# Building the one-hot matrix block by block in a graph kernel: seven scalar comparisons in place of one broadcast comparison

**Profile.** The page is one execution under the profiler, slowest core; times in us unless marked ns, Lnnn a source line. Parts: engine busy times, 40 slices in busy tenths (PEclk is TensorE's granted clock), DMA queues, the critical chain, the costliest instruction groups (busy, mean ns, idle before and its releaser), DMA issues. The chain is left out here.

```text
span 5865.7 us, 110305 instructions
## 1 busy us (share of the span) xinstructions
PE 5129.1 (87%) x24194; PEld 3596.2 (61%) x24194; DVE 4824.4 (82%) x14485; ACT 2054.5 (35%) x6836; POOL 1684.9 (29%) x1602
## 2 busy tenths in 40 slices
PE   0189979999979999987888887999999959999999
PEld 0056657777757777764555554555555536667766
DVE  7667759999978999986877876777777769999998
ACT  0067745555545555541111102222222212222222
POOL 0100024444424444425454530000000024334442
PEclk9999979999989999998999998999999979999999
DMA  0056645454534545536677764555555447777775
GB/s 18 15 191 210 210 141 158 156 161 156 156 122 138 157 155 162 157 115 192 211 217 221 214 187 151 177 177 177 177 177 177 164 167 253 250 239 256 249 249 183
DMA packets 927974, 1032.28 MB, mean 176 GB/s; under 512 B 77344, under 2 KB 845256, under 8 KB 927824
## 3 DMA queue, kind: packets, MB, share of 16 engines
q1 hardware_dynamic: 839504, 898.82, 47.1%
q0 software_dynamic: 88320, 131.95, 7.5%
HBM read 743.14 MB, written 418.35 MB: 198 GB/s over the span
## 5 line engine op out<-in xcount | busy, mean ns | idle before, releaser
L855 POOL DMA_INDIRECT gat_rows<-table,gat_place x784 | 811.0, 1034 | 1501.4 <-DVE gat_place L900 659.2
L1652 PE MATMUL qkv_product<-w_qkv,qkv_hidden_t 128*128 128x256 f32 (+1 forms) x3136 | 1081.6, 488 | 0.0
L1722 POOL DMA_INDIRECT dot_rows<-kv_table,dot_place x392 | 424.5, 1083 | 1891.9 <-issue 1382.2
L1051 PE MATMUL gat_p_next<-kept_w_gat,gat_mean_t 128*128 128x280 f32 x3136 | 881.8, 404 | 0.0
L1652 PEld LDWEIGHTS qkv_product<-w_qkv,qkv_hidden_t 128*128 128x128 f32 x3136 | 566.7, 191 | 231.7 <-issue 188.3
L1051 PEld LDWEIGHTS gat_p_next<-kept_w_gat,gat_mean_t 128*128 128x128 f32 x3136 | 578.3, 191 | 150.7 <-DVE gat_mean_t L944 41.0
L1542 DVE TENSOR_TENSOR qkv_rows<-qkv_product,b_qkv_row 128x256 f32<-128x256 f32 (+1 forms) x784 | 399.9, 552 | 275.2 <-PE qkv_product L1652 272.6
L1180 POOL DMA_INDIRECT gat_rows<-table,gat_place x392 | 425.3, 1085 | 484.9 <-DVE gat_x_rows L1267 314.4
L1033 PE MATMUL gat_p_sum<-gat_rows,gat_onehot 128*128 128x264 f32 x1568 | 505.0, 404 | 20.5 <-DVE gat_rows L921 3.6
L1105 ACT ACTIVATE gat_mean_t<-gat_p_mean,kept_b_col 128x128 f32<-128x128 f32 x1568 | 494.4, 372 | 47.5 <-PE gat_p_mean L1042 41.0
L1114 ACT COPY gat_out_rows<-gat_p_next 128x264 f32<-128x264 f32 x784 | 296.5, 378 | 608.4 <-PE gat_p_next L1051 608.4
(11 more groups left out here) (260 smaller groups left out, 9719.4 us busy)
## 6 DMA issues: line engine op xcount, KB each, us to landing
gat_rows<-table SPq DMA_DIRECT2D x168, 896.0 KB, 5.3
table<-gat_out_rows SPq DMA_DIRECT2D x112, 924.0 KB, 4.3
kv_table<-qkv_rows SPq DMA_DIRECT2D x56, 1792.0 KB, 9.4
table<-first_rows SPq DMA_DIRECT2D x56, 924.0 KB, 4.2
q_table<-qkv_rows SPq DMA_DIRECT2D x56, 924.0 KB, 4.3
dot_q_rows<-q_table SPq DMA_DIRECT2D x56, 924.0 KB
x<-gat_x_rows SPq DMA_DIRECT2D x56, 896.0 KB, 5.0
dot_rows<-kv_table SPq DMA_DIRECT2D x56, 896.0 KB, 9.6
```

The source lines that it names most:

```text
L855: pool.indirect_dma_start(rows[:, a.s, b, 0, :], None, table_in, bass.IndirectOffsetOnAxis(place[:, a.s, b:b + 1], 0), bounds_check=N - 1, ...
L1051: last = nc.tensor.matmul(p_next[q][:, 0:WCOLS], mean_t[:, ring(a, b), c, :], k.w_gat[:, layer + 1, c, :], start=(c == 0), stop=(c == 1))
L1652: last = nc.tensor.matmul(product[m][out][:, 0:cols], hidden_t[:, r, c, :], w[:, c, :], start=(c == 0), stop=(c == 1))
L1722: pool.indirect_dma_start(rows[:, a.s, b, 0:KV], None, kv_table, bass.IndirectOffsetOnAxis(place[:, a.s, b:b + 1], 0), bounds_check=N - 1, ...
```

**Timings so far.**

| what | us |
|---|---|
| median of three runs (5862.34 to 5873.54) | 5872.57 |
| the profiled execution's own time | 5867.43 |
| its span in the trace | 5865.7 |
| TensorE busy over the span | 5129.1 (87%) |
| VectorE busy over the span | 4824.4 (82%) |

**Reference program.**

```python
def _gat_layer(x, W, al, ar, b, src, dst, apply_act):
    h = (x @ W).reshape(N_NODES, HEADS, HEAD_DIM)
    e = leaky_relu(einsum(h, al)[src] + einsum(h, ar)[dst], 0.2)
    m = segment_max(e, dst);  ex = exp(e - m[dst])
    a = ex / segment_sum(ex, dst)[dst]
    out = segment_sum(h[src] * a[:, :, None], dst) + b
    return leaky_relu(out, 0.01) if apply_act else out

h = relu(layernorm(x));  x = x + gat(gat(gat(h)))
h = relu(layernorm(x))
q, k, v = (h @ Wq.T + bq) * scaling, h @ Wk.T + bk, h @ Wv.T + bv
s = einsum("edh,edh->eh", q[row], k[col])         # softmax over the edges of a row
x = x + segment_sum(attn * v[col], row) @ Wo.T + bo
```

**Change tried.** The comparison of the node numbers with the local node of each edge is split into one operation per block. It compares the row of 128 node numbers with one number per partition, instead of broadcasting both sides to 7 x 128. The operation stands in each block's turn of the loop, in the place where the whole batch's stood at block 4. The transposes wait for the blocks that they read.

```diff
-    def make(self, dve, a):
-        node = self.graph.local[:, bass.ds(a.i * BATCH, BATCH)]
-        dve.tensor_tensor(self.rows[:, a.s],
-                          self.k.iota_f[:, 0:P].unsqueeze(1).to_broadcast([P, BATCH, P]),
-                          node.unsqueeze(2).to_broadcast([P, BATCH, P]), ALU.is_equal).then_inc(self.made, 1)
+    def make(self, dve, a, b):
+        node = self.graph.local[:, bass.ds(a.i * BATCH + b, 1)]
+        dve.tensor_scalar(self.rows[:, a.s, b, :], self.k.iota_f[:, 0:P], node, None, ALU.is_equal).then_inc(self.made, 1)
 
     def turn(self, pe, a, g):
-        if g == 0:
-            pe.wait_ge(self.made, a.i + 1)
+        pe.wait_ge(self.made, a.i * BATCH + (G0 if g == 0 else BATCH))
         pe.wait_ge(self.copied, a.i * 2 + g)
...
                 for h in range(3):
-                    hot.make(dve, Batch(0, h))
+                    for b in range(BATCH):
+                        hot.make(dve, Batch(0, h), b)
...
                     ahead(weigh_own, a, b, 3, after)
                     if b == 3 and after >= 2:
                         soft.take_larger(dve, a.plus(2), logits, a.i + 3)
-                    if b == 4 and after >= 3:
-                        hot.make(dve, a.plus(3))
+                    if after >= 3:
+                        hot.make(dve, a.plus(3), b)
                     ahead(average, a, b, 3, after)
```

The last graph layer has the same edit. In the dot layer it stands after the head sums:

```diff
                     ahead(sum_heads, a.plus(2), b, 4, after - 2)
-                    if b == 4 and after >= RG:
-                        hot.make(dve, a.plus(RG))
+                    if after >= RG:
+                        hot.make(dve, a.plus(RG), b)
                     ahead(average, a, b, 3, after)
                     finish(a, b)
```

**Forecast.** Limits differed by stage: TensorE and VectorE in turn in two graph layers, VectorE's sums in the last, VectorE in the dot layer. Terms -40, -25 and +20 us gave about -45 us: 5827 us, range 5775 to 5882.

**Effect.** Slower: a run takes 3.8% more time than it did.

The changed kernel takes 6090.36 us (6084.88 to 6112.84, four runs) against 5873.06 us before: a ratio of 1.0381, 95% interval 1.0350 to 1.0411. The profiled execution has a span of 6093.3 us against 5865.7. It is slower by 217 us, where 45 us less was forecast.

The account below looks back on a forecast made before the run.

Parts of the forecast that it names:

- The cost of a piece: Each 128-element comparison: about 274 ns, slot 0.19 us; seven take 1.36 us, so VectorE's work grows 0.36 us per batch.
- The gain in the first two layers: First two graph layers: about half of TensorE's wait for messages and hidden rows won, 0.35 us x 112 = -40 us.
- The slower outcome that had been considered: All 224 batches: no gap filled, every mean delayed, 0.36 us each, +81 us, 5953 us; chance of slower 0.14.
- The step on the last graph layer: Last graph layer: one operation on the sum-to-mean loop; removing it wins 0.44 us net x 56 = -25 us.
- The dot layer's term: Dot layer: other work already fills the gap, so the pieces cost 0.36 x 56 = +20 us.

**Why the prediction was wrong.**

**The main cause, which the sum had no term for, is code.** The prediction's sum counted what the operations hold VectorE for and put the code of six more operations per batch at nothing, and it took the first two layers to run alike; they run the same text, and one lost 51 us while the other won 35. Seven operations per batch (one for each block, called pieces here) in place of one made VectorE's loop of four batches 48 instructions longer (298 to 346 in the first layer). In the first and the last graph layer the loop's code was then fetched again in every turn: about five code packets came per turn of the loop, and VectorE waited 4.3 us (first layer) and 5.6 us (last: 61.8 us in 11 turns) after the loop branch. In one turn of the first layer TensorE, left without messages to add up, was busy 1.31 of 5 us and came back at a granted clock of 0.55. Two runs show it. With 166 instructions that run once put ahead of the loops, so that the same loops lie elsewhere, the changed kernel took 5898.9 us instead of 6090.4; and the kernel before, with 52 such instructions and no other edit, took 6024.4 us instead of 5866.5. The Trainium skill, in "Runtime: NRT & Kernel Launch", section "Instruction fetch mechanics", says that a taken branch to a target outside the window that the sequencer holds forces a fetch before execution goes on; the waits here agree. The same section of the Trainium skill gives two blocks of 256 instructions for that window. In this case the packets are of 8 KB, and loops of up to 348 instructions run without a reload while one of 288 does not. The changed loops begin at instructions 895, 1492 and 2084 of VectorE's program and are 346, 348 and 288 long; no offset of blocks of 256, two held, gives reloads in the first and the last and none in the second, whereas three stretches of 128 fit, and the measurement decides.

A sign of it stood in the trace of the kernel before: in the dot layer, whose loop had 388 instructions, five code packets came in every turn, and VectorE waited 35.0 us in 12 turns after the loop branch.

**The cost of a piece was right.** A duration of 274 ns and a slot of 0.19 us (the time until the next operation can start) were worked out from two groups of operations with a scalar per partition in the trace of the kernel before, of other lengths and output types; the trace has 277 ns and 0.19 us, so VectorE's work grew by 0.35 us per batch (0.36 foretold).

**The gain in the first two layers was right in kind and too small.** TensorE's waits for VectorE's messages and hidden rows, 0.67 us per batch, were counted as half won; the pieces' work less the gaps that they fill (0.36 and 0.55 us per batch) was worked out and not added. With the loop free of reloads the turn of four batches fell from 60.76 to 58.15 us, 0.65 us per batch, which is nearly the whole; with the code moved by the 166 instructions, neither wait is left in the first layer (19.0 and 15.9 us before, 880 to 1665). VectorE's idle time ahead of the mean fell from 28.9 to 1.4 us over both layers: the gap of 0.11 us between two operations of which one needs the other's result was filled. The second layer won 35 us outright. The slower outcome that had been considered, in which no gap is filled and every batch pays 0.36 us, did not happen; the time came out slower for another reason.

**The step on the last graph layer failed by itself.** It said that the one operation for a whole batch lay on the loop from sum to mean to next sum, so that taking it away would win 1.00 us per batch, 0.44 net of the pieces. With the reloads gone (the run with 166 instructions ahead of the loops), the turn was longer than before instead, 63.1 us against 60.8, or 0.58 us per batch. At that point VectorE would mostly have waited for TensorE's softmax transpose: the wait rose from 22.6 to 65.6 us when the operation went, and with the code moved in the same way and the seven pieces put together at block 4 it was 13.3 us and the turn 61.4 us. Spread, the pieces cost by the slots and the gap about 7 x (0.19 - 0.11) = 0.56 us per batch, an estimate near the 2.3 us of a turn. Putting each piece behind the mean instead of ahead of it changed nothing (62.9 us).

**The dot layer's term was too small.** +20 us was foretold from the pieces' work alone, and the layer took 58 us longer. The work is there (0.35 us per batch). The layer's loop was reloaded in every turn already, with five code packets, and has six in the changed kernel. What the reloads cost changes with where the code lies: in the kernel before with 52 instructions put ahead of the first loop, the layer took 37 us more with not one of its operations changed. How the rest of the 58 us divides between longer reloads and TensorE's later starts was not isolated.

**The range failed with the sum.** It had room for a wrong size of what was counted, not for a stage that runs alike in two layers and loses in one.

**What to carry to other kernels.**

Before an operation in an unrolled loop is split, count that engine's instructions per turn, address instructions included, and look for code packets and an "issue" wait at the first operation after the loop branch; here loops of 288 to 348 instructions cost or spared some 4 to 10 us a turn by their place alone. When two layers with the same text differ, look at the place of the code; when a shift by instructions that run once changes the time, it was the place and not the work. And an operation that ends a busy stretch may stand in a hole: look at the wait just behind it before counting its time as won.

**What the runs showed of the hardware.**

- Instructions that do nothing for the result, run once, moved a kernel of 5866 us by +158 us, and the changed one by -191 us.
- VectorE's loops of 172 to 244 instructions had no code packets in their turns in any run (single ones at a loop's start or end apart), those of 388 and 436 had five or six in every turn of every run, and those of 288 to 348 had none or about five, by where they began.
- The wait after the loop branch in the first layer of the changed kernel was 4.84 us in one turn, with code in packets of 8 KB, and TensorE's granted clock was 0.55 and 0.77 in the next two stretches of 10 us.
- VectorE's comparison with a scalar per partition took 277 ns for 128 elements and held the engine for 0.19 us (seven in a row 1.37 us), against 1.00 us for the one operation of 896 elements on two tensors.
